# Two gathered-adapter layers: the low-rank A turned once for all slots and dealt by GpSimd, and the first residual added at the eviction

## The diff under test

All 512 rows of A (32 slots of rank 16, 1 MB) are loaded in one DMA into the weight ring, turned by sixteen transposes in window 1, and split once into a table of all slots. For every pair GpSimd copies ("deals") the eight slots' columns out of this table into one of two buffers. GpSimd no longer adds the identity to layer 0's weights; both halves of x1 are taken by VectorE, which adds x at the eviction, and `split_own` on VectorE now stands between the two halves. `base` stands ahead of `lora_h` in an even visit. The ring has five slots instead of seven.

```diff
-NW, NB, NO = 7, 4, 3
-STAGE = 3
+NW, NB, NO = 5, 4, 3
+STAGE = 1
...
+            free_slot(A_ITEM)
+            sp.dma_start(w_raw[:, A_ITEM % NW, :, :], lora_a.rearrange("(g p) d -> p g d", p=P)).then_inc(w_in[A_ITEM % NW], 16)
...
+            def deal_a(g):                       # GpSimd
+                if g >= 2:
+                    pool.wait_ge(h_done, g - 1)
+                at = load_values(pool, f"lora{g}_", T_LORA + 2 * G * g, 2 * G, 0, (SLOTS - 1) * R)
+                for k in range(2 * G):
+                    of = a_slots[:, bass.ds(at[k] // R, 1), :, :, :]
+                    pool.tensor_copy(a_parts[:, g % 2, :, k // G, :, R * (k % G):R * (k % G) + R], of.rearrange("p s c h r -> p (s c) h r"))\
+                        .then_inc(a_dealt, 1)
...
             for v in range(NA):                  # GpSimd
-                if v + 3 <= item(NA - 1):
-                    add_identity_to(v + 3)
                 if v > LAG and v % 2 == 1:
                     store(v - LAG - 1)
                     store(v - LAG)
                 if v >= LAG and v % 2 == 0:
                     lora_b_in(v - LAG + 2)
                     lora_b_in(v - LAG + 3)
+                    if v <= NA - 2:
+                        deal_a((v - LAG) // 2 + 1)
...
-            def take_x1(v, to):                  # ScalarE, first half
-                act.activation(xx[:, 0:2, bass.ds(to, n)], banks(0)[:, :, 0:n], ACT.Copy).then_inc(x1_by_act, 1)
...
+            def split_a(k):                      # ScalarE, four times, in visit 1
+                of, hi, lo = a_group(k)
+                act.wait_ge(a_turned, k + 1)
+                act.activation(hi, of, ACT.Copy).then_inc(a_hi_ready, 1)
...
                 for ob in range(C):              # TensorE, window(v)
-                    if ob == 3 and v >= LAG - 1 and v % 2 == 1:
-                        turn_a((v - LAG + 1) // 2)
+                    if v == LAG - 1 and ob >= 2:
+                        turn_a(2 * ob - 4)
+                        turn_a(2 * ob - 3)
...
             def base(t):                         # TensorE
+                if t == 0:
+                    pe.wait_ge(a_lo_ready, A_GROUPS)
+                if t % 2 == 0:
+                    pe.wait_ge(own_lo_ready, t // 2 + 1)
...
                 if v >= LAG and v % 2 == 0:
+                    base(v - LAG)
                     lora_h((v - LAG) // 2)
-                    base(v - LAG)
...
-            def take_x1(v, to):                  # VectorE, second half
-                dve.tensor_copy(xx[:, 2:4, bass.ds(to, n)], banks(1)[:, :, 0:n]).then_inc(x1_by_dve, 1)
+            def take_x1(v, h, to, at):           # VectorE, both halves
+                n, obs = widest(v) * T, slice(2 * h, 2 * h + 2)
+                dve.wait_ge(mm_half, 2 * v + h + 1)
+                dve.tensor_tensor(xx[:, obs, bass.ds(to, n)], banks(h)[:, :, 0:n], xx[:, obs, bass.ds(at, n)], ALU.add)\
+                    .then_inc(x1_ready, 1)
...
+                take_x1(v, 0, to[v % 4], at[v % 4])
                 if v >= LAG and v % 2 == 0:
                     split_own((v - LAG) // 2)
                 if v == LAG - 1:
                     split_w1(0)
                     split_w1(1)
-                if v >= LAG - 1 and v % 2 == 1:
-                    split_a((v - LAG + 1) // 2)
-                take_x1(v, to[v % 4])
+                take_x1(v, 1, to[v % 4], at[v % 4])
+                if v == LAG - 1:
+                    for k in range(A_GROUPS):
+                        split_a(k)
```

More of the change, by code:

```diff
@@ L37 @@
 PLAN_DIAG, PLAN_PLACE, PLAN_ALL = 11, 16, 19
-NW, NB, NO = 7, 4, 3
-STAGE = 3
-W1_ITEM = 2
+NW, NB, NO = 5, 4, 3
+STAGE = 1
+W1_ITEM, A_ITEM = 2, 3
+A_GROUPS = SLOTS * R // P
 PIECES = ((0, 2), (2, 2), (4, 2), (6, 2), (8, 2), (10, 2), (12, 2), (14, 1), (15, 1))
@@ L49, in item @@
 def item(v):
-    return v if v < W1_ITEM else v + 1
+    return v if v < W1_ITEM else v + 2
 def window_of(i):
-    return i if i < W1_ITEM else i - 1
+    return i if i < W1_ITEM else i - 2
 def ranks_for(v):
@@ L108, in two_adapter_layers @@
         own = sb("own", [P, 2, C, 2, 2 * P], f32r)
-        a_raw = sb("a_raw", [P, 2, D])
-        a_parts = sb("a_parts", [P, C, 2, 2, HALF], f32r)
+        a_slots = sb("a_slots", [P, SLOTS, C, 2, R], f32r)
+        a_parts = sb("a_parts", [P, 2, C, 2, 2, HALF], f32r)
         b_raw = sb("b_raw", [P, NB, D])
@@ L123, in two_adapter_layers @@
         PB = ctx.enter_context(nc.psum_tensor("PB", [P, C, D], f32))
-        Hb, S = PB[:, 2, :], PB[:, 3, :]
+        Hb = PB[:, 2, :]
         h_by = Hb.rearrange("p (j s t) -> p j s t", j=2, s=2)
-        a_by = S.rearrange("p (c j r) -> p c j r", c=C, j=2)
         bc_ps = PB[0:B, 2, 0:2 * B]
@@ L135, in two_adapter_layers @@
         x_in = [sem(f"x_in{k}") for k in range(len(PIECES))]
-        a_in = [sem(f"a_in{k}") for k in range(2)]
         b_in = [sem(f"b_in{k}") for k in range(NB)]
@@ L148, in two_adapter_layers @@
         ranks_by_act, ranks_by_dve = sem("ranks_by_act"), sem("ranks_by_dve")
-        mm_half, x1_by_act, x1_by_dve = sem("mm_half"), sem("x1_by_act"), sem("x1_by_dve")
+        mm_half, x1_ready = sem("mm_half"), sem("x1_ready")
         own_hi_ready, own_lo_ready = sem("own_hi_ready"), sem("own_lo_ready")
-        a_turned, a_hi_ready, a_lo_ready = sem("a_turned"), sem("a_hi_ready"), sem("a_lo_ready")
+        a_turned, a_hi_ready, a_lo_ready, a_dealt = sem("a_turned"), sem("a_hi_ready"), sem("a_lo_ready"), sem("a_dealt")
         b_hi_ready, b_lo_ready = sem("b_hi_ready"), sem("b_lo_ready")
@@ L184, in x_piece, with a_group @@
             return w_raw[:, STAGE + i // C, i % C:i % C + n, :]
+        def a_group(k):
+            by_slot = PB[:, C - 1 - k, :].rearrange("p (c s r) -> p s c r", c=C, r=R)
+            return by_slot, a_slots[:, P // R * k:P // R * k + P // R, :, 0, :], a_slots[:, P // R * k:P // R * k + P // R, :, 1, :]
         def pairs(h):
@@ L222, in free_slot @@
                     sp.wait_ge(w1_lo_ready, 2)
+                elif i - NW == A_ITEM:
+                    sp.wait_ge(a_turned, A_GROUPS)
                 elif i >= NW:
@@ L234, in adapter_in @@
                 sp.dma_start(w_raw[:, i % NW, :, :], weights[bass.ds(a, 1), :, :, :]).then_inc(w_in[i % NW], 16)
[L236 to L243, removed]
             sp.wait_ge(table_ready, 1)
@@ L249, in _ @@
             sp.dma_start(w_raw[:, W1_ITEM % NW, :, :], w1).then_inc(w_in[W1_ITEM % NW], 16)
+            free_slot(A_ITEM)
+            sp.dma_start(w_raw[:, A_ITEM % NW, :, :], lora_a.rearrange("(g p) d -> p g d", p=P)).then_inc(w_in[A_ITEM % NW], 16)
             adapter_in(2)
-            lora_a_in(0)
-            adapter_in(3)
-            adapter_in(4)
             sp.dma_start(bias_sb[:, :], bias).then_inc(s_bias, 16)
             redo = redo_count(sp)
-            adapter_in(5)
-            lora_a_in(1)
-            for v in range(6, NA):
+            for v in range(3, NA):
                 adapter_in(v)
[L260 to L263, removed]
             at = last_rows(sp, 0)
@@ L279, in _ @@
                 sp.dma_start(w_raw[0:T, 2, 0, :], x[bass.ds(row, T), :]).then_inc(redo_in, 16)
-                sp.dma_start(a_raw[0:R, 0, :], lora_a[bass.ds(lora, R), :]).then_inc(redo_in, 16)
+                sp.dma_start(w_raw[0:R, 3, 0, :], lora_a[bass.ds(lora, R), :]).then_inc(redo_in, 16)
                 sp.dma_start(b_raw[0:R, 0, :], lora_b[bass.ds(lora, R), :]).then_inc(redo_in, 16)
@@ L288, in _, with add_identity_to_w1 @@
         def _(pool):
[L289 to L296, removed]
+            def add_identity_to_w1():
+                pool.wait_ge(w_in[W1_ITEM % NW], 16)
+                slot = w_raw[:, W1_ITEM % NW, :, :]
+                own = bass.AP(slot.tensor, slot.offset, [list(slot.ap[0]), [D + P, C], [1, P]])
+                pool.tensor_tensor(own, own, ident.unsqueeze(1).to_broadcast([P, C, P]), ALU.add).then_inc(w_diag, 1)
             def lora_b_in(t):
@@ L311, in _ @@
             pool.wait_ge(s_cst, 16)
[L312 to L316, removed]
             pool.wait_ge(lora_rows_ready, 1)
@@ L320, in _ @@
             lora_b_in(1)
-            add_identity_to(2)
+            add_identity_to_w1()
+            pool.wait_ge(table_ready, 1)
+            pool.wait_ge(a_hi_ready, A_GROUPS)
+            pool.wait_ge(a_lo_ready, A_GROUPS)
+            deal_a(0)
             for v in range(NA):
-                if v + 3 <= item(NA - 1):
-                    add_identity_to(v + 3)
                 if v > LAG and v % 2 == 1:
@@ L337, in split_w1 @@
                 obs = slice(2 * P * h, 2 * P * h + 2 * P)
-                act.wait_ge(w_diag, W1_ITEM + 2)
+                act.wait_ge(w_diag, 1)
                 act.activation(w1_hi[:, :, obs], w_raw[:, W1_ITEM % NW, :, obs], ACT.Copy).then_inc(w1_hi_ready, 1)
@@ L347, in own_rank @@
                 act.activation(xx[:, :, at:at + T], x_all[:, :, bass.ds(row, T)], ACT.Copy).then_inc(ranks_by_act, 1)
-            def take_x1(v, to):
```

(49 more changed lines are left out.)

## The computation

```python
# x: (64, 32, 512); ids0, ids1: (64,)
w = L0_weight[ids0]                                   # (64, 512, 512)
x = x + einsum('bsi,boi->bso', x, w)
A, Bm = lora_As[ids1], lora_Bs[ids1]                  # (64, 512, 16), (64, 16, 512)
base = einsum('bti,oi->bto', x, W) + b
lora = einsum('btr,bro->bto', einsum('bti,bir->btr', x, A), Bm)
x = x + base + lora * 2.0
```

## Baseline

| | before |
|---|---|
| time, median of 3 runs | 156.97 us |
| the profiled execution: time, span | 156.54 us, 154.4 us |
| PE busy (matmul) | 147.6 us, 96% of the span |
| VectorE (DVE) busy | 83.1 us, 54% |
| ScalarE (ACT) busy | 54.8 us, 35% |
| GpSimd (POOL) busy | 56.8 us, 37% |
| granted TensorE clock | 1.0 of full speed throughout |
| PE's share of the chain that ended last | 87% |

### Its profile

One profiled execution on the slowest core, in us unless ns is written; L12 is line 12 of the kernel. 1 busy time (PEld: TensorE's weight loads), 2 busy tenths in 40 slices (PEclk: granted clock), 3 DMA queues, 4 the chain that ended last, 5 costly groups with the idle time before them and its releaser, 6 DMA issues.

```text
span 154.4 us, 3036 instructions
## 1 busy us (share of the span) xinstructions
PE 147.6 (96%) x964; PEld 134.1 (87%) x964; DVE 83.1 (54%) x163; ACT 54.8 (35%) x127; POOL 56.8 (37%) x53
## 2 busy tenths in 40 slices
PE   6999799999999999999999999999999999999990
PEld 5599589999898989899989998999898989898770
DVE  0753702784834467443854585468447644736831
ACT  3177611742362316503460346204400630434300
POOL 2000148436502680248304831583258126300500
PEclk9999999999999999999999999999999999999999
DMA  4999999999999997184918581332134202500322
GB/s 101 378 393 379 393 405 340 372 406 327 377 335 372 418 310 289 55 331 129 370 35 347 171 332 41 102 111 97 36 102 136 72 28 82 162 4 0 136 70 68
DMA packets 10767, 33.26 MB, mean 215 GB/s; under 512 B 2112, under 2 KB 3328, under 8 KB 8704
## 3 DMA queue, kind: packets, MB, share of 16 engines
q1 hardware_dynamic: 8016, 24.74, 45.7%
q0 software_dynamic: 2400, 7.87, 14.0%
q10 hardware_dynamic: 336, 0.46, 1.1%
HBM read 28.87 MB, written 4.19 MB: 214 GB/s over the span
## 4 chain that ended last, share of the span: by engine, by line
PE 87%; DVE 6%; DMA 2%; issue 2%; ACT 1%; DVEq 0%; ACTq 0%
PE PA L495 44%; PE PB L505 8%; PE PB L506 8%; PE PB L507 8%; PE PB L516 4%; PE PA L439 4%; PE PB L479 2%; DMA mt<-meta 2%; PE PB L525 2%; PE PB L524 2%; DVE o_tok L702 1%; PE PB L432 1%; PE PB L439 1%; ACT own L360 1%; PE PA L505 1%
## 5 line engine op out<-in xcount | busy, mean ns | idle before, releaser
L495 PE MATMUL PA<-xx,w_raw 128*128 x512 | 72.2, 298 | 1.1 <-DVE xx L659 1.1
L495 PEld LDWEIGHTS PA<-xx,w_raw 128*128 128x128 f32 x512 | 69.8, 191 | 3.3 <-issue 1.5
L307 POOL DMA_INDIRECT out<-o_tok,rows x14 | 17.6, 1256 | 58.7 <-DVE o_tok L702 58.4
L292 POOL TENSOR_TENSOR w_raw<-w_raw,cst 128x512 f32<-128x512 f32 (+1 forms) x18 | 22.5, 1248 | 25.3 <-DMA w_raw<-weights 25.1
L506 PE MATMUL PB<-w_lo,own 128*128 128x512 f32 x56 | 22.0, 393 | 0.0
L505 PE MATMUL PB<-w_hi,own 128*128 128x512 f32 x56 | 22.0, 393 | 0.0
L507 PE MATMUL PB<-w_hi,own 128*128 128x512 f32 x56 | 21.8, 389 | 0.0
L664 DVE COPY xx<-PA 128x256 f32 (+4 forms) x16 | 7.7, 479 | 20.7 <-PE PA L495 20.6
L352 ACT ACTIVATE xx<-PA 128x256 f32 (+4 forms) x16 | 6.9, 431 | 29.7 <-PE PA L495 29.6
L702 DVE TENSOR_TENSOR o_tok<-PB,bias_sb 128x512 f32<-128x512 f32 x14 | 9.5, 687 | 13.9 <-PE PB L525 13.9
L301 POOL DMA_INDIRECT b_raw<-lora_b,lora_rows x16 | 15.6, 975 | 3.9 <-issue 3.7
(11 more groups left out here) (97 smaller groups left out, 148.7 us busy)
## 6 DMA issues: line engine op xcount, KB each, us to landing
w_raw<-weights SPq DMA_DIRECT2D x15, 1024.0 KB, 10.8
w_raw<-x SPq DMA_DIRECT2D x7, 512.0 KB, 7.1
a_raw<-lora_a SPq DMA_DIRECT2D x64, 32.0 KB
w_raw<-weights SPq DMA_DIRECT2D x2, 512.0 KB, 7.3
w_raw<-w SPq DMA_DIRECT2D x1, 1024.0 KB, 11.4
w_raw<-x SPq DMA_DIRECT2D x2, 256.0 KB, 9.5
bias_sb<-bias SPq DMA_DIRECT2D x1, 256.0 KB, 13.0
b_raw<-lora_b,lora_rows POOLq DMA_INDIRECT x16, 6.2
```

Of the source, the lines that this page charges most:

```text
L292: pool.tensor_tensor(own, own, ident.unsqueeze(1).to_broadcast([P, blocks, P]), ALU.add).then_inc(w_diag, 1)
L307: pool.indirect_dma_start(out, bass.IndirectOffsetOnAxis(ap=rows[:, t:t + 1], axis=0), o_tok[:, t % NO, :], None).then_inc(o_out[t % NO], 16)
L495: mm = pe.matmul(banks(h)[:, ob % 2, 0:n], w_raw[:, slot, c, P * ob:P * ob + P], xx[:, c, bass.ds(at, n)], start=(c == 0), stop=(c == C - 1))
```

## Measured

Slower: a run takes 0.77% more time than it did.

The changed kernel takes 158.66 us (median of 20 runs, 157.65 to 161.91) against 157.41 us of the kernel before, run beside it (median of 20). The ratio is 1.0077, 95% interval 1.0053 to 1.0102: slower by 0.8%. A few disturbed runs, two of the changed kernel's twenty, are left out of the ratio.

A forecast was written before the change was run, and what follows sets the result against it. TensorE, busy 96% of the span, was taken to set the end. The sum was 157.0 - 1.8 + 1.2 + 3.5 + 1.5 = 161.4, put at 160.5 us as overlaps may soften the waits, range 156.0 to 164.5.

The forecast's parts named there:

- TensorE sets the end, and only the transposes come off it: On TensorE, busy 96% of the span: sixteen of 32 transposes go, four costing 0.44 us, a gain of about 1.8 us.
- `split_own` is done 0.3 us late in four narrow pairs: On VectorE: `split_own` follows the window's first half, `base` needs it right behind the window; some 0.3 us late, 1.2 us.
- The way from `lora_h` to `adapted`: Behind `base`, in five narrow pairs: one window hides the way, which shares time with GpSimd; 0.7 us late each, 3.5 us.
- a way of 3.75 us against 3.5: From `lora_h` to `adapted`: VectorE steps, ScalarE and B's two parts take about 3.75 us, one window hides 3.5.
- the failed step: On the h chain: eight GpSimd deals, estimated at 0.4 us each, fall into the same stretch as VectorE's steps; within 0.7 us.
- Visit 2 loses 1.5 us: In visit 2 on VectorE: four A splits of 0.69 us and the ranks come ahead of `split_own`, costing 1.5 us.
- the last two terms: The narrow pairs' lateness on the way from `lora_h` to `adapted`, 3.5 us, and visit 2's A splits and ranks, 1.5 us.

## Looking back

### Why the forecast had the direction and not the size

The forecast was 160.5 us, slower by 3.5; measured is slower by 0.8%, about 1.25 us. The main cause of the measured loss is two short waits of TensorE per narrow pair of visits (two visits of 128 columns each), 0.3 to 0.4 us each: one for `split_own`, which now stands behind the first eviction (the copy of the window's first half out of PSUM), at the first matmul of `base`, and one for the way from `lora_h` to `adapted`, because `base` now stands ahead of `lora_h`. With both instruction orders put back as they were before the change, and everything else of it kept, the kernel takes 155.51 us, ratio 0.9896 to the kernel before, and a narrow pair 14.49 us instead of 15.15 (14.96 before); its slowest run, 156.92 us, lies below the fastest of the changed kernel, 157.65. With only `lora_h` put back ahead of `base` it took 156.97 us and with only `split_own` put back ahead of the first eviction 156.78 us; each takes about 0.37 us off a narrow pair.

Step by step:

- TensorE sets the end, and only the transposes come off it, 1.8 us: held. Sixteen of 32 were saved, 1.76 us at 0.44 us for four, and with both orders put back a narrow pair gained 0.47 us on the kernel before, little more than its own group of four.
- `split_own` is done 0.3 us late in four narrow pairs, 1.2 us: held. The chain that ended last shows 0.04 us of idle time and a first matmul of 0.50 us instead of 0.23 in each, 0.31 us. With `split_own` put back first, TensorE loads this operand 3.46 us after the window's start; in the changed kernel 3.76 us after, 0.30 us later.
- The way from `lora_h` to `adapted`, hidden now by one window only, is 0.7 us late in five pairs, 3.5 us: the wait was there, in those five pairs, but this term was sized at twice its price. The pairs show about 0.3 us (0.07 us of idle time, 0.47 instead of 0.23 us; 0.36 by the run with `lora_h` put back), some 1.5 to 1.9 us in all. The 0.7 had two parts. One was a way of 3.75 us against 3.5 that hide it, 0.25 us. That came out near the measured 0.3 partly by luck: the steps listed for the way (4 x 0.45 + 0.46 + 0.57 + 0.69) add to 3.52, not 3.75; it measured 3.61 (from 106.97 to 110.58 in visits 10 and 11), and the window hid 3.29 of it (until 110.26, 3.46 us after its start, where the load stands when nothing waits). The other part, the remaining 0.45, is the failed step: that GpSimd's deals (its copies out of the table of A) would stretch the VectorE steps on this way as its adds had done. In the narrow pairs they ran beside `base` and ended before `lora_h` did, and h_own took 417 ns, where beside the adds it had averaged 959, a mean of long steps and undisturbed ones of 0.42 us. When they were made to run beside those steps, the time did not move (158.68 us): the copies grew from 306 to 474 ns, VectorE's steps stayed at 417.
- Visit 2 loses 1.5 us to four splits of A ahead of `split_own`: a third of it came. Up to window 4 the changed kernel is 0.53 us behind beyond its transposes. That window 2, with 192 columns, hid the rest is a reading of the trace and was not tried.

With the last two terms at their measured size the sum reads -1.8 + 1.2 + 1.7 + 0.5 = +1.6 us, against 0.8 to 1.6 us by the interval of the ratio.

On the lock between the two engines: the Trainium skill, "SBUF — State Buffer", section "SBUF: two separate sides", says of the port pair that GpSimd and a VectorE step with two SBUF inputs share that "whichever ... starts first gets the pair for the whole instruction" and that the other one blocks. The traces agree only in part. With the deals moved, h_all, which has two SBUF inputs, began 0.11 us ahead of the first deal and kept its 0.42 us, and the deals stretched to 474 ns. But in the kernel before a VectorE step paid although by the recorded starts it was ahead of the add:

```profile
103.14 0.96 POOL L301 DMA_INDIRECT b_raw<-lora_b,lora_rows  x1 [0.30 <-issue]
...
103.63 2.07 DVE L692 TENSOR_TENSOR h_own<-h_all,cst 64x256 f32<-64x256 f32 x1
```

GpSimd's add followed at 104.13 us, 0.50 us after h_own, and ended at 105.42; h_own lasted until 105.70. Of the eight pairs of that kernel six have one such long step, of 1.45 to 2.13 us; in five of the six the order is the same, with an indirect DMA of GpSimd still running when the step began. Whether that decides who pays is not shown, so the side that loses must be read from the trace of the program at hand.

### What to carry to other kernels

When one engine is busy for 95% of the span, work taken off it is worth its full price only if the orders that hide its operands' latencies stay; here two swaps cost 3 us and the saved work brought 1.8. An operand that is ready just as the engine gets to it is already late: it must be there by the time that its load could have started, here 0.27 us before the last matmul ahead of it was over. And a delay read from two engines colliding should not be carried over to another instruction mix as a price; look first whether the new work falls into the same stretch, then who would wait, and whether the mean mixes long steps with undisturbed ones.

### What the hardware showed that was not expected

An operand that is ready when the window's last matmul ends is already late. In the timeline of visit 10 `split_own` ends at 102.92 us and the window at 102.94, so the operand seems to be on time; yet 0.31 us are lost. The run with `split_own` put back ahead of the first eviction, where nothing waits at this place, shows why:

```profile
97.73 3.73 PE L482 MATMUL PA<-xx,w_raw 128*128 x32
...
101.19 0.19 PEld L496 LDWEIGHTS PB<-w_hi,own 128*128 128x128 f32 x1
101.22 0.48 PE L496 MATMUL PB<-w_hi,own 128*128 128x512 f32 x1
```

There the load of the operand begins 3.46 us after the window's start, 0.27 us before the window's last matmul is over. In the changed kernel it begins 3.76 us after (102.97 against 99.21). These 0.30 us are the whole loss, so the wait costs its lateness and no more. In both kernels the matmul follows its load within 0.03 us. Inside the stream, loads run further ahead, 0.23 us at the start of a window:

```profile
98.98 3.77 PEld L482 LDWEIGHTS PA<-xx,w_raw 128*128 128x128 f32 x32
...
99.21 3.73 PE L482 MATMUL PA<-xx,w_raw 128*128 x32
```

The Trainium skill, "TensorE: Matmul & The Clock Gate", section "Architectural detail: the array is 16× 32×32, not 1× 128×128", says that TensorE's queue can pull weight loads ahead of running matmuls; the trace agrees, with these 0.23 us.

Why the adds, at 1.25 us each, made one of VectorE's two small steps 1.0 to 1.7 us longer in six of eight pairs, and the deals in the moved position none, was read from two traces and not tried by itself; whether width or order alone decides it stays open.
